# A cross-attention and ternary feed-forward kernel on Trainium2: one row scaling moved to GpSimd, filling products added, and every engine's list placed anew

## Chip, cores and metric

One core of a Trainium2 chip runs the whole kernel. The metric is the time of one execution in microseconds (us), lower is better. All engines of the core run their own instruction lists in order and meet only through semaphores.

## The reference, cut to what matters

```python
x = x + mha(layernorm(x), ctx, ctx)        # x (4, 256, 256), ctx (4, 64, 256), 16 heads, causal mask
n = layernorm(x)
# bit_linear(x, w): rows of x quantised to 8 bits by their largest value, w to {-1, 0, 1} by its mean absolute value
h = silu(bit_linear(n, w_gate)) * bit_linear(n, w_up)      # 256 -> 1024
h = rms_norm(h, ln_weight)
x = x + bit_linear(h, w_down)                              # 1024 -> 256
```

The mask lets query i see keys up to i - 192. The first 192 queries of each batch see none, all their scores are equal, and their attention is the mean of the context. Only the last 64 queries of each batch need scores.

## The kernel before, in words

The 1024 rows of x are eight tiles of 128. Tiles 0 to 3 are the first 128 rows of each batch, tiles 4 and 5 rows 128 to 191 of two batches each, tiles 6 and 7 the last 64 queries of two batches each, which alone have real attention.

**Front, attention.** TensorE transposes the keys (`keys_t`, L911) and the normalised queries (`queries_t`, L923). ScalarE writes the keys apart by head (`keys_out`, L444) and the queries (`queries_out`, L458). `scores(0)` and `scores(1)` (L946) fill four banks; VectorE's `soften(i)` (L664) masks a bank and takes the row maxima, TensorE subtracts them (`centre`, L961), ScalarE takes `exp` (L486), TensorE transposes the probabilities (`p_fill`, L990), ScalarE copies them out (`p_out`, L491), and `weigh` (L1019) multiplies them with the values. VectorE's `attend` (L714) divides and adds, for tiles 6 and 7.

**Front, rows.** For tiles 0 to 3 TensorE adds the mean of the context (`context_means`, L933) and x (`add_rows`, L940); ScalarE copies the sum out (`y_out`, L452). `pair_means` (L968) does the same for tiles 4 and 5. VectorE takes the statistics (`tile_stats`, L731), GpSimd the inverse deviation (`rows_rstd`, L340) and the normalised rows (`normalise`, L349), VectorE their largest values (`quantise_rows`, L696), GpSimd scales and rounds them (`scale_rows`, L361), TensorE transposes them in float16 (`x_fill`, L1008), and VectorE or ScalarE copies them out (`rows_t`, L706 and L496). Tiles go in pairs, the groups 0 to 3 or xA to xD.

**Front, weights.** Each of the three matrices (m = GATE, UP, DOWN) is loaded in halves of 512 KB on SyncE's queue, in the order gate 0, gate 1, up 0, up 1, x of tiles 4 and 5, down 0, down 1, `lnw`. `abs_sum(m, k)` (L464) on ScalarE sums the absolute values of a half; the first, gate 0, is `abs_first` (L658) on VectorE. `mean(m)` (L980) on TensorE sums over partitions, `weight_scale(m)` (L674) on VectorE takes the reciprocal. Then half 0 is scaled on ScalarE (`scale_weight`, L474) and half 1 on VectorE (L684), both are rounded on GpSimd (`round_weight`, L369), transposed on TensorE (`w_fill(m, k)`, L997) and clipped while copied out (`weight_t`, L690 and L480).

**Feed-forward, for each tile t.** `project(GATE, t)` and `project(UP, t)` (L1034) on TensorE; `silu(t)` (L511) on ScalarE; `hidden(t)` (L740) on VectorE makes `us`, the product; `weigh_h(t)` (L375) on GpSimd multiplies by the norm's weights to `hw`; `square(t)` (L519) on ScalarE sums the squares, `rms(t)` (L390) on GpSimd takes their root; `largest(t)` (L750), `denominator(t)`, `invert(t)` on VectorE give the factor `rec2`; `scale_h(t)` (L538) on ScalarE multiplies `hw` by it and rounds to `hr`; `h_fill(t)` (L1055) on TensorE transposes `hr`; `h_out(t)` copies it out, on VectorE for tiles 2, 3, 5 and 7 (L775), else on ScalarE (L529); `down(t)` (L1065) on TensorE; `finish(t)` (L785) on VectorE adds the residual; then the store. Of tile 7 the second halves of `weigh_h` and `scale_h` are VectorE's (`weigh_last`, L794, `scale_last`, L803).

**What sets the order.** The lists at the end of each engine's section are written out by hand, one call a line, and an engine never passes over a call that waits. All transposes go through two PSUM banks in turn, by the list `FILLS`: fill n can't begin until the reader of fill n - 2 is done (`begin`, L896, `READ`). `hw` has three buffers, `hr` two, `us` three. `warm(n)` (L904) lets TensorE multiply zeros by zeros n times, 512 columns each; nothing reads the result. `row_factors(g)` (L503), `up_factors` (L384) and `down_factor(t)` (L769) are small preparations.

Of the kernel before, what the change touches and what calls it, by code (L numbers as in the profile page):

```python
# [5 lines left out]
ALU = mybir.AluOpType  # L6
# [17 lines left out]
MAGIC16 = MAGIC + 0x6600  # L24


def xattn_bitnet_ffn(nc: bass.Bass, x: bass.AP, ctx_kv: bass.AP, w_gate: bass.AP, w_up: bass.AP,
# [28 lines left out]
    FILLS = ["kT", "qT", "mean0", "mean1", "w00", "w01", "p0", "w10", "w11", "p1", "mean2", "xA", "p2", "p3",  # L56
             "xB", "w20", "xC", "w21", "h0", "h1", "xD", "h2"]
    FILLS += [f"h{t}" for t in range(3, T)]
    WARM = [9, 2, 2, 1, 2]

    with ExitStack() as stack:
# [141 lines left out]
        hr_ready = sem("hr_ready")  # L203
# [34 lines left out]
        def group_of(t):  # L238
            return [i for i, (a, n) in enumerate(GROUPS) if a <= t][-1]

# [49 lines left out]
        def _(pool):  # L290
# [84 lines left out]
            def weigh_h(t):  # L375

                n = I if t < T - 1 else I // 2
                pool.wait_ge(s_lnw, 16)
                pool.wait_ge(us_ready, t + 1)
                if t >= 3:  # L380
                    pool.wait_ge(hr_ready, t - 2)
                pool.tensor_tensor(hw[:, t % 3, 0:n], us[:, t % 3, 0:n], lnw[:, 0:n], ALU.mult).then_inc(hw_ready, 1)  # L382

# [17 lines left out]
            up_factors()  # L401
            normalise(0)
            round_weight(UP, 1)
# [5 lines left out]
            normalise(2)  # L409
            scale_rows(1)  # L410
            round_weight(DOWN, 1)
            scale_rows(2)
            weigh_h(0)
            round_weight(DOWN, 0)
            weigh_h(1)
            rms(0)
            rms(1)
            weigh_h(2)
            rms(2)
            rows_rstd(4, PAIRS + 6, 2)  # L420
# [6 lines left out]
            weigh_h(5)  # L427
            rms(5)
            weigh_h(6)
            rms(6)  # L430
            weigh_h(7)
            rms(7)

        @block.scalar
        def _(act):
# [102 lines left out]
            def scale_h(t):  # L538
# [4 lines left out]
                if t >= 2:  # L543
                    filled(act, f"h{t - 2}")
                act.activation(hr[:, t % 2, 0:n], hw[:, t % 3, 0:n], ACT.Copy, bias=MAGIC16,  # L545
                               scale=rec2[:, t, 0:1]).then_inc(hr_ready, 1)
# [8 lines left out]
            keys_out()  # L555
            queries_out()
            abs_sum(GATE, 1)
            abs_sum(UP, 0)
            y_out(0)
            abs_sum(UP, 1)  # L560
            scale_weight(GATE)
            exp(0)
            y_out(1)
            scale_weight(UP)
            abs_sum(DOWN, 0)
            exp(1)
            weight_t(GATE)
            p_out(0)
            y_out(2)
            abs_sum(DOWN, 1)  # L570
            weight_t(UP)
            exp(2)
            row_factors(0)
            p_out(1)
            exp(3)
            load_table(ACT.Silu, 1)
            silu(0)
            p_out(2)
            p_out(3)
            row_factors(1)  # L580
            silu(1)
            scale_weight(DOWN)
            silu(2)
            square(0)
            row_factors(2)
            silu(3)
            square(1)
            square(2)
            rows_t(2)
            scale_h(0)  # L590
            scale_h(1)
            h_out(0)
            silu(4)
            weight_t(DOWN)
            square(3)
            silu(5)
            h_out(1)
            square(4)
            rows_t(3)
            row_factors(3)  # L600
            scale_h(2)
            silu(6)
            square(5)
            scale_h(3)
            silu(7)
            square(6)
            scale_h(4)
            square(7)
            scale_h(5)
            h_out(4)  # L610
# [9 lines left out]
        def _(dve):  # L620
# [173 lines left out]
            def weigh_last():  # L794
# [4 lines left out]
                dve.wait_ge(hr_ready, t - 2)  # L799
# [15 lines left out]
            soften(0)  # L815
            weight_scale(GATE)
            scale_weight(GATE)
            tile_stats(0)
            soften(1)
            weight_scale(UP)  # L820
            tile_stats(2)
            weight_t(GATE)
            scale_weight(UP)
            soften(2)
            quantise_rows(0)
            soften(3)
            weight_t(UP)
            tile_stats(4)
            quantise_rows(1)
            weight_scale(DOWN)  # L830
            rows_t(0)
# [5 lines left out]
            largest(0)  # L837
            hidden(2)
            weight_t(DOWN)
            largest(1)  # L840
            denominator(0)
            denominator(1)
            invert(0)
            attend()
            invert(1)
            pair_stats()
            hidden(3)
            largest(2)
            down_factor(0)
            hidden(4)  # L850
            denominator(2)
# [5 lines left out]
            hidden(5)  # L857
            down_factor(2)
            denominator(3)
            finish(1)  # L860
            invert(3)
            largest(4)
            h_out(2)
            denominator(4)
            hidden(6)
            largest(5)
            h_out(3)
            invert(4)
            hidden(7)
# [3 lines left out]
            down_factor(3)  # L873
            denominator(6)
            finish(2)
            invert(6)
            weigh_last()
            down_factor(4)
            largest(7)
            h_out(5)  # L880
            denominator(7)
            finish(3)
            invert(7)
            finish(4)
            scale_last()
            down_factor(5)
            finish(5)
            h_out(7)
            down_factor(6)
            finish(6)  # L890
            down_factor(7)
# [3 lines left out]
        def _(pe):  # L895
# [159 lines left out]
            def h_fill(t):  # L1055
                dst = begin(f"h{t}")[:, :].bitcast(F16)
                pe.wait_ge(hr_ready, t + 1)
# [26 lines left out]
            context_means(0)  # L1084
            queries_t()
            context_means(1)
            scores(0)
            add_rows(0)
            mean(GATE)
            add_rows(1)  # L1090
            centre(0)
            scores(1)
            mean(UP)
            w_fill(GATE, 0)
            w_fill(GATE, 1)
            centre(1)
            p_fill(0)
            pair_means()
            w_fill(UP, 0)
            w_fill(UP, 1)  # L1100
# [74 lines left out]
```

## Time and profile before

| | us |
|---|---|
| median of 3 runs | 72.48 |
| lowest and highest | 72.36, 73.59 |
| the profiled execution | 72.45 |
| its span in the trace | 70.7 |
| TensorE busy | 57.6 (81%) |
| ScalarE busy | 53.5 (76%) |
| VectorE busy | 53.4 (76%) |
| GpSimd busy | 47.5 (67%) |

The profile comes from one execution. Its span runs from the first to the last thing recorded; what the metric has beyond it lies around the span. In rows PE is TensorE (PEld its weight loads), ACT is ScalarE, DVE VectorE, POOL GpSimd, SP SyncE, and L12 is line 12 of the kernel.

### The profile page before, as it was taken

What the parts mean: (1) busy time and instruction counts of PE and PEld (TensorE: products, weight loads), DVE (VectorE), ACT (ScalarE), POOL (GpSimd) and SP (SyncE); (2) the same over time, 40 slices, a digit from 0 to 9 for tenths busy, and PEclk for the clock granted to TensorE, in tenths of its full rate; (3) what the DMA queues carried; (4) which work ended last, traced back from release to release, by engine and by line L of the source; (5) the groups of instructions that cost most, each with busy time, mean ns of one, the idle gap of its engine ahead of it and who ended that gap; (6) DMA issues with size and microseconds to landing.
All of it is one profiled execution on the core that took longest, in us unless ns stands there. A gap on an engine that the chain in (4) does not pass through costs nothing. (4 is left out here: it accounts for less than half of the span.)

```text
span 70.7 us, 1371 instructions
## 1 busy us (share of the span) xinstructions
PE 57.6 (81%) x433; PEld 32.7 (46%) x437; DVE 53.4 (76%) x121; ACT 53.5 (76%) x78; POOL 47.5 (67%) x79
## 2 busy tenths in 40 slices
PE   3997959999899398499889968795789979499910
PEld 1316151553674265365138923371645544367900
DVE  1002391099999999868698999999999999993940
ACT  0710938649799977989999999999999999957000
POOL 4886800005889999999999898999999899000000
PEclk9999999999999999999999999999999999999999
DMA  0599999999300000000000000000220000204143
GB/s 0 155 261 284 349 347 348 315 338 412 158 0 9 0 0 0 5 0 0 0 5 5 9 0 0 0 0 0 74 70 5 9 0 0 74 0 137 28 122 84
DMA packets 5414, 6.37 MB, mean 90 GB/s; under 512 B 416, under 2 KB 5024, under 8 KB 5408
## 3 DMA queue, kind: packets, MB, share of 16 engines
q1 hardware_dynamic: 4672, 5.64, 25.8%
q10 hardware_dynamic: 736, 0.66, 3.7%
q8 instruction: 3, 0.05, 0.3%
q14 instruction: 3, 0.02, 0.1%
HBM read 5.24 MB, written 1.05 MB: 89 GB/s over the span
## 5 line engine op out<-in xcount | busy, mean ns | idle before, releaser
L382 POOL TENSOR_TENSOR hw<-us,lnw 128x1024 f32<-128x1024 f32 (+1 forms) x8 | 17.8, 2227 | 0.5 <-ACT hr L545 0.5
L1051 PE MATMUL wide<-w_t,n_xt 128*128 128x512 bf16 x61 | 15.2, 380 | 2.4 <-DVE us L747 1.1
L372 POOL TENSOR_SCALAR wtern<-wraw 128x1024 bf16<-128x1024 f32 x6 | 6.2, 1045 | 8.0 <-DVE wraw L687 7.9
L747 DVE SCALAR_TENSOR_TENSOR us<-wide,inv_s,sg 128x1024 f32<-128x1024 f32 x8 | 10.2, 1281 | 0.8 <-ACT sg L516 0.6
L755 DVE TENSOR_REDUCE hmax<-hw 128x1 f32<-128x1024 f32 x8 | 9.7, 1214 | 0.4 <-POOL hw L382 0.3
L1051 PEld LDWEIGHTS wide<-w_t,n_xt 128*128 128x128 bf16 x64 | 5.5, 97 | 8.7 <-DVE us L747 2.1
L516 ACT ACTIVATE sg<-wide,cg 128x1024 f32<-128x1024 f32 x8 | 8.9, 1113 | 0.2
L545 ACT ACTIVATE hr<-hw,rec 128x1024 f32<-128x1024 f32 (+1 forms) x8 | 8.7, 1092 | 0.3 <-DVE rec L767 0.2
L526 ACT ACTIVATE junk<-us 128x1025 f32<-128x1025 f32 x8 | 8.4, 1056 | 0.0
L1078 PE MATMUL acc<-w_t,n_ht 128*128 128x256 bf16 x64 | 8.1, 272 | 0.3 <-ACT n_ht L534 0.3
L909 PE MATMUL wide<-zeros 128*128 128x512 bf16 x18 | 6.3, 505 | 1.3 <-DVE zeros L640 1.2
L1078 PEld LDWEIGHTS acc<-w_t,n_ht 128*128 128x128 bf16 x64 | 5.9, 97 | 2.4 <-issue 1.3
L1061 PE MATMUL ring<-ident,hr 128*128 128x128 f16 x64 | 4.9, 218 | 2.0 <-ACT hr L545 2.0
L1061 PEld LDWEIGHTS ring<-ident,hr 128*128 128x128 f16 x64 | 3.8, 97 | 4.2 <-issue 4.1
L358 POOL TENSOR_SCALAR xn<-ys,negmean,rstd 128x256 f32<-128x256 f32 x8 | 5.3, 668 | 0.4
L471 ACT ACTIVATE junk<-wraw 128x1024 f32<-128x1024 f32 x5 | 5.2, 1049 | 0.2 <-DMA wraw<-in_L_ffn_w_up_dram 0.2
L449 ACT ACTIVATE k_bd<-ring,lane 128x512 f32<-128x512 f32 x4 | 2.4, 688 | 3.2 <-PE ring L919 3.2
L791 DVE SCALAR_TENSOR_TENSOR xs<-acc,cd,ys 128x256 f32<-128x256 f32 x8 | 3.8, 477 | 1.2 <-PE acc L1078 1.1
L534 ACT ACTIVATE n_ht<-ring 128x1024 bf16<-128x1024 f16 x4 | 4.1, 1018 | 0.8 <-PE ring L1061 0.8
L393 POOL TENSOR_TENSOR den<-sumsq,half 128x1 f32<-128x1 f32 x8 | 4.3, 541 | 0.3 <-ACT junk L526 0.3
L1005 PE MATMUL ring<-identb,wtern 128*128 128x128 bf16 x48 | 3.3, 219 | 1.4 <-POOL wtern L372 1.1
L442 ACT ACT_TABLE_LOAD x2 | 2.6, 1283 | 2.2 <-issue 2.2
(100 smaller groups left out, 112.5 us busy)
## 6 DMA issues: line engine op xcount, KB each, us to landing
wraw<-in_L_ffn_w_gate_dram SPq DMA_DIRECT2D x2, 512.0 KB, 6.9
wraw<-in_L_ffn_w_up_dram SPq DMA_DIRECT2D x2, 512.0 KB, 8.9
wraw<-in_L_ffn_w_down_dram SPq DMA_DIRECT2D x2, 512.0 KB, 8.1
xs<-in_x_dram SPq DMA_DIRECT2D x1, 512.0 KB, 5.6
lnw<-in_L_ffn_ln_weight_dram SPq DMA_DIRECT2D x1, 512.0 KB, 9.2
out_dram<-xs SPq DMA_DIRECT2D x4, 128.0 KB, 1.7
xs<-in_x_dram SPq DMA_DIRECT2D x3, 128.0 KB, 7.2
ctxs<-in_ctx_dram SPq DMA_DIRECT2D x1, 256.0 KB, 3.8
```

Source lines behind the costliest of these rows:

```text
L358: pool.tensor_scalar(xn[:, t, :], ys[:, t, :], negmean[:, t:t + 1], rstd[:, PAIRS + t:PAIRS + t + 1], ALU.add, ALU.mult).then_inc(xn_ready, 1)
L372: pool.tensor_scalar(wtern[m][:, n * k:n * (k + 1)], wraw[m][:, n * k:n * (k + 1)], 1.0, -MAGIC, ALU.mult, ALU.add).then_inc(wt_ready, 1)
L382: pool.tensor_tensor(hw[:, t % 3, 0:n], us[:, t % 3, 0:n], lnw[:, 0:n], ALU.mult).then_inc(hw_ready, 1)
L516: act.activation(sg[:, k % 2, :], gate_ps[:, :], ACT.Silu, scale=cg[:, k:k + 1]).then_inc(silu_ready, 1)
L526: act.activation(junk[:, t % 2, 0:I + 1], us[:, t % 3, 0:I + 1], ACT.Square, scale=FLOOR, accum_out=sumsq[:, t:t + 1]).then_inc(sq_ready, 1)
L545: act.activation(hr[:, t % 2, 0:n], hw[:, t % 3, 0:n], ACT.Copy, bias=MAGIC16, scale=rec2[:, t, 0:1]).then_inc(hr_ready, 1)
L747: dve.scalar_tensor_tensor(us[:, t % 3, 0:I], up_ps[:, :], inv_s[:, t:t + 1], sg[:, t % 2, :], ALU.mult, ALU.mult).then_inc(us_ready, 1)
L755: dve.tensor_reduce(hmax[:, t:t + 1], hw[:, t % 3, :], AX.X, ALU.max, apply_absolute_value=True).then_inc(hmax_ready, 1)
L909: pe.matmul(y_ps[1], zeros[:, 0:P], zeros[:, :], start=True, stop=True)
L1051: last = pe.matmul(ps[:, 512 * j:512 * (j + 1)], n_xt[:, t, h, :], w_t[m][:, h, 512 * j:512 * (j + 1)], start=(h == 0), stop=(h == HH - 1))
L1061: last = pe.transpose(dst[:, P * c:P * (c + 1)], low16(hr[:, t % 2, P * c:P * (c + 1)]), ident16[:, :])
L1078: last = pe.matmul(acc_ps[t % 2][:, 0:D], n_ht[:, t % 2, c, :], w_t[DOWN][:, c, :], start=(c == 0), stop=(c == C - 1))
```

## The change

GpSimd gets a `scale_h` of its own, called for tile 4 only, and ScalarE's list loses that call. The semaphore `hr_ready` is split in two, one for each engine that scales, and `scaled(t)` tells a reader which of the two to wait for, and up to which count. The first `warm` has 10 products in place of 9, and a `warm` of 2 is put between `context_means(0)` and `queries_t`. The lists of all four engines and `FILLS` are reordered. Nothing else that is computed changes.

```diff
     GATE, UP, DOWN = range(3)
-    FILLS = ["kT", "qT", "mean0", "mean1", "w00", "w01", "p0", "w10", "w11", "p1", "mean2", "xA", "p2", "p3",
-     "xB", "w20", "xC", "w21", "h0", "h1", "xD", "h2"]
+    FILLS = ["kT", "qT", "mean0", "mean1", "w00", "p0", "w01", "w10", "w11", "xA", "mean2", "p1", "xB", "p2",
+     "p3", "xC", "h0", "w20", "w21", "h1", "xD", "h2"]
     FILLS += [f"h{t}" for t in range(3, T)]
-    WARM = [9, 2, 2, 1, 2]
+    WARM = [10, 2, 2, 1, 2]
     with ExitStack() as stack:
 def sb(name, shape, dt=F32):
...
 rec_ready = sem("rec_ready")
 hwd_ready = sem("hwd_ready")
 hrd_ready = sem("hrd_ready")
-hr_ready = sem("hr_ready")
+hra_ready = sem("hra_ready")
+hrp_ready = sem("hrp_ready")
 nhta_ready = sem("nhta_ready")
 nhtd_ready = sem("nhtd_ready")
 down_ps = sem("down_ps")
...
 def group_of(t):
     return [i for i, (a, n) in enumerate(GROUPS) if a <= t][-1]
+ON_POOL = [4]
+def scaled(t):
+    mine = t in ON_POOL
+    return (hra_ready, hrp_ready)[mine], sum((u in ON_POOL) == mine for u in range(t + 1))
 def weight_blocks(m, k):
...
         pool.wait_ge(s_lnw, 16)
         pool.wait_ge(us_ready, t + 1)
         if t >= 3:
-            pool.wait_ge(hr_ready, t - 2)
+            pool.wait_ge(*scaled(t - 3))
         pool.tensor_tensor(hw[:, t % 3, 0:n], us[:, t % 3, 0:n], lnw[:, 0:n], ALU.mult).then_inc(hw_ready, 1)
+    def scale_h(t):
+        pool.wait_ge(rec_ready, t + 1)
+        pool.wait_ge(hw_ready, t + 1)
+        if t >= 2:
+            filled(pool, f"h{t - 2}")
+        pool.tensor_scalar(hr[:, t % 2, :], hw[:, t % 3, :], rec2[:, t, 0:1], MAGIC16, ALU.mult,
+                           ALU.add).then_inc(hrp_ready, 1)
     def up_factors():
...
     round_weight(GATE, 1)
     round_weight(GATE, 0)
     rows_rstd(1, PAIRS, 2)
-    up_factors()
+    round_weight(UP, 1)
     normalise(0)
-    round_weight(UP, 1)
     round_weight(UP, 0)
...
     normalise(2)
+    up_factors()
     scale_rows(1)
-    round_weight(DOWN, 1)
     scale_rows(2)
     weigh_h(0)
-    round_weight(DOWN, 0)
+    rms(0)
     weigh_h(1)
-    rms(0)
     rms(1)
+    round_weight(DOWN, 1)
     weigh_h(2)
     rms(2)
+    round_weight(DOWN, 0)
     rows_rstd(4, PAIRS + 6, 2)
     normalise(3)
     weigh_h(3)
...
     weigh_h(4)
     rms(4)
     weigh_h(5)
+    weigh_h(6)
     rms(5)
-    weigh_h(6)
+    scale_h(4)
     rms(6)
+    rms(7)
     weigh_h(7)
-    rms(7)
 @block.scalar
 def _(act):
...
         if t >= 2:
             filled(act, f"h{t - 2}")
         act.activation(hr[:, t % 2, 0:n], hw[:, t % 3, 0:n], ACT.Copy, bias=MAGIC16,
-                       scale=rec2[:, t, 0:1]).then_inc(hr_ready, 1)
+                       scale=rec2[:, t, 0:1]).then_inc(hra_ready, 1)
     def store_odd(t):
...
     load_table(ACT.Exp, 0)
     keys_out()
+    abs_sum(GATE, 1)
     queries_out()
-    abs_sum(GATE, 1)
     abs_sum(UP, 0)
+    scale_weight(GATE)
+    abs_sum(UP, 1)
     y_out(0)
-    abs_sum(UP, 1)
-    scale_weight(GATE)
+    y_out(1)
+    abs_sum(DOWN, 0)
     exp(0)
-    y_out(1)
     scale_weight(UP)
-    abs_sum(DOWN, 0)
+    p_out(0)
+    weight_t(GATE)
+    abs_sum(DOWN, 1)
+    y_out(2)
+    row_factors(0)
     exp(1)
-    weight_t(GATE)
-    p_out(0)
-    y_out(2)
-    abs_sum(DOWN, 1)
+    exp(2)
     weight_t(UP)
-    exp(2)
-    row_factors(0)
-    p_out(1)
     exp(3)
     load_table(ACT.Silu, 1)
+    row_factors(1)
     silu(0)
+    p_out(1)
+    silu(1)
+    square(0)
     p_out(2)
     p_out(3)
-    row_factors(1)
-    silu(1)
+    row_factors(2)
+    silu(2)
+    square(1)
     scale_weight(DOWN)
-    silu(2)
-    square(0)
-    row_factors(2)
+    scale_h(0)
     silu(3)
-    square(1)
     square(2)
     rows_t(2)
-    scale_h(0)
     scale_h(1)
     h_out(0)
     silu(4)
+    square(3)
     weight_t(DOWN)
-    square(3)
+    h_out(1)
     silu(5)
-    h_out(1)
-    square(4)
-    rows_t(3)
     row_factors(3)
     scale_h(2)
+    rows_t(3)
+    square(4)
     silu(6)
-    square(5)
     scale_h(3)
     silu(7)
+    square(5)
     square(6)
-    scale_h(4)
     square(7)
+    h_out(4)
     scale_h(5)
-    h_out(4)
     scale_h(6)
     h_out(6)
     scale_h(7)
...
         t = T - 1
         dve.wait_ge(s_lnw, 16)
         dve.wait_ge(us_ready, T)
-        dve.wait_ge(hr_ready, t - 2)
+        dve.wait_ge(*scaled(t - 3))
         dve.tensor_tensor(hw[:, t % 3, I // 2:I], us[:, t % 3, I // 2:I], lnw[:, I // 2:I],
                           ALU.mult).then_inc(hwd_ready, 1)
...
     query_stats()
     queries()
     abs_first()
-    soften(0)
     weight_scale(GATE)
     scale_weight(GATE)
+    soften(0)
+    soften(1)
     tile_stats(0)
-    soften(1)
     weight_scale(UP)
+    scale_weight(UP)
+    weight_t(GATE)
     tile_stats(2)
-    weight_t(GATE)
-    scale_weight(UP)
     soften(2)
     quantise_rows(0)
     soften(3)
+    tile_stats(4)
     weight_t(UP)
-    tile_stats(4)
     quantise_rows(1)
+    rows_t(0)
     weight_scale(DOWN)
-    rows_t(0)
     scale_weight(DOWN)
...
     largest(0)
+    denominator(0)
+    invert(0)
     hidden(2)
+    largest(1)
+    attend()
+    denominator(1)
+    pair_stats()
+    invert(1)
+    hidden(3)
+    down_factor(0)
+    largest(2)
     weight_t(DOWN)
-    largest(1)
-    denominator(0)
-    denominator(1)
-    invert(0)
-    attend()
-    invert(1)
-    pair_stats()
-    hidden(3)
-    largest(2)
-    down_factor(0)
+    denominator(2)
     hidden(4)
-    denominator(2)
     down_factor(1)
...
     finish(0)
-    hidden(5)
-    down_factor(2)
     denominator(3)
     finish(1)
+    hidden(5)
     invert(3)
+    h_out(2)
+    down_factor(2)
     largest(4)
-    h_out(2)
+    hidden(6)
+    down_factor(3)
     denominator(4)
-    hidden(6)
-    largest(5)
     h_out(3)
     invert(4)
+    largest(5)
     hidden(7)
...
     invert(5)
-    down_factor(3)
+    weigh_last()
     denominator(6)
+    invert(6)
     finish(2)
-    invert(6)
-    weigh_last()
     down_factor(4)
+    finish(3)
+    h_out(5)
     largest(7)
-    h_out(5)
     denominator(7)
-    finish(3)
     invert(7)
+    scale_last()
     finish(4)
-    scale_last()
     down_factor(5)
+    down_factor(6)
     finish(5)
     h_out(7)
-    down_factor(6)
+    down_factor(7)
     finish(6)
-    down_factor(7)
     finish(7)
 @block.tensor
...
     def h_fill(t):
         dst = begin(f"h{t}")[:, :].bitcast(F16)
-        pe.wait_ge(hr_ready, t + 1)
+        pe.wait_ge(*scaled(t))
         if t == T - 1:
             pe.wait_ge(hrd_ready, 1)
         for c in range(C):
...
     warm(WARM[0], zeros_ready, 1)
     keys_t()
     context_means(0)
+    warm(WARM[1], const_pe, 2)
     queries_t()
+    mean(GATE)
+    scores(0)
     context_means(1)
-    scores(0)
     add_rows(0)
-    mean(GATE)
     add_rows(1)
+    mean(UP)
+    w_fill(GATE, 0)
     centre(0)
     scores(1)
-    mean(UP)
-    w_fill(GATE, 0)
-    w_fill(GATE, 1)
     centre(1)
     p_fill(0)
+    w_fill(GATE, 1)
     pair_means()
     w_fill(UP, 0)
+    centre(2)
     w_fill(UP, 1)
-    centre(2)
     centre(3)
-    p_fill(1)
+    x_fill(0)
     mean(DOWN)
-    x_fill(0)
     project(GATE, 0)
     project(UP, 0)
-    p_fill(2)
-    p_fill(3)
+    p_fill(1)
     project(GATE, 1)
     x_fill(1)
+    p_fill(2)
     project(UP, 1)
+    p_fill(3)
     project(GATE, 2)
     project(UP, 2)
-    project(GATE, 3)
-    w_fill(DOWN, 0)
     weigh(0)
     x_fill(2)
     weigh(1)
-    w_fill(DOWN, 1)
+    project(GATE, 3)
     project(UP, 3)
     h_fill(0)
     project(GATE, 4)
+    w_fill(DOWN, 0)
     project(UP, 4)
+    w_fill(DOWN, 1)
+    h_fill(1)
     project(GATE, 5)
     down(0)
-    h_fill(1)
+    down(1)
     project(UP, 5)
     x_fill(3)
-    down(1)
+    h_fill(2)
     project(GATE, 6)
-    h_fill(2)
     project(UP, 6)
     project(GATE, 7)
-    down(2)
     h_fill(3)
     project(UP, 7)
+    down(2)
     down(3)
...
     h_fill(6)
+    down(5)
     warm(5, silu_ready, T)
-    down(5)
     h_fill(7)
     down(6)
     down(7)
```

## Rows read from the trace of the kernel before

**Rows 1.** The page's table of slices: busy tenths in 40 slices of the span

```profile
DVE  1002391099999999868698999999999999993940
ACT  0710938649799977989999999999999999957000
POOL 4886800005889999999999898999999899000000
```

**Rows 2.** The chain that ended last: start us, us, what

```profile
65.29 0.45 PE ring L1061 x8
```

**Rows 3.** Busy windows (ScalarE two, VectorE, GpSimd): length, busy us (instructions), clock

```profile
30.42:44.29 13.87, 13.46 (x19) 1.00 0.01 2
44.29:55.09 10.80, 10.80 (x16) 1.00 0.07 24
...
31.66:56.84 25.18, 23.74 (x45) 1.00 0.04 12
...
33.21:55.36 22.15, 21.13 (x22) 1.00 0.04 13
```

**Rows 4.** Timeline of GpSimd: start us, us, instruction, [idle ahead <-releaser]

```profile
16.71 2.17 POOL L372 TENSOR_SCALAR wtern<-wraw 128x1024 bf16<-128x1024 f32 x2 [7.89 <-DVE wraw L687]
...
22.20 2.06 POOL L372 TENSOR_SCALAR wtern<-wraw 128x1024 bf16<-128x1024 f32 x2
...
26.64 0.93 POOL L366 TENSOR_SCALAR xn<-xn,s_x 128x256 f32<-128x256 f32 x2
```

**Rows 5.** Timeline of TensorE, the front and the last transposes

```profile
1.24 4.02 PE L909 MATMUL wide<-zeros 128*128 128x512 bf16 x9 [1.24 <-DVE zeros L640]
...
6.79 2.07 PE L937 MATMUL wide<-ctxs,avg 128*128 128x512 f32 x2
9.65 1.11 PE L930 MATMUL ring<-ident,qn 128*128 128x128 f32 x4 [0.79 <-DVE qn L655]
...
12.40 1.58 PE L954 MATMUL acc<-k_bd,q_t 64*64 64x256 f32 x16
...
14.88 0.50 PE L986 MATMUL ring<-absum,fillN 128*128 128x1 f32 x4
...
17.14 1.09 PE L954 MATMUL wide<-k_bd,q_t 64*64 64x256 f32 x16
...
65.12 0.61 PE L1061 MATMUL ring<-ident,hr 128*128 128x128 f16 x8
```

**Rows 6.** Timeline of VectorE, the front and the last reduction

```profile
14.09 0.75 DVE L670 COPY_PREDICATED_SCALAR acc<-masked,mval 128x512 f32 x1 [3.27 <-PE acc L954]
...
15.49 0.15 DVE L676 TENSOR_SCALAR wmean<-ring 128x1 f32<-128x1 f32 x1
...
15.87 0.75 DVE L687 TENSOR_SCALAR wraw<-wraw,wscale 128x1024 f32<-128x1024 f32 x1
...
60.90 1.22 DVE L755 TENSOR_REDUCE hmax<-hw 128x1 f32<-128x1024 f32 x1
```

**Rows 7.** SyncE's issues, and issue to landing of the first two

```profile
3.17 1.06 SPq L264 DMA_DIRECT2D wraw<-in_L_ffn_w_gate_dram  x2
...
DMA to landing us min/median/max: 6.4/6.9/7.4
```

**Rows 8.** Timeline of ScalarE, the front

```profile
10.80 0.60 ACT L461 ACTIVATE q_t<-ring 128x512 f32<-128x512 f32 x1 [1.42 <-PE ring L930]
11.30 1.05 ACT L471 ACTIVATE junk<-wraw 128x1024 f32<-128x1024 f32 x1
...
15.08 0.60 ACT L455 ACTIVATE ys<-wide 128x512 f32<-128x512 f32 x1 [1.31 <-PE wide L943]
...
30.42 1.12 ACT L516 ACTIVATE sg<-wide,cg 128x1024 f32<-128x1024 f32 x1
```

**Rows 9.** GpSimd's prices: mean ns by form, then a line's min/median/max ns

```profile
L366 POOL TENSOR_SCALAR xn<-xn,s_x 128x256 f32<-128x256 f32 x8 | 3.7, 473 | 0.0
...
L358 POOL TENSOR_SCALAR xn<-ys,negmean,rstd x8: 544/550/1083, 20.6 to 45.1; 128x256 f32<-128x256 f32 x8
```

## The prediction, made before the changed kernel ran

> **What bounds the kernel now.** I read the page's table of slices first [rows 1]: VectorE, ScalarE and GpSimd show 9s almost throughout the second and third quarter of the span, so in the middle three engines are full at once and none alone is the bound. The chain that ended last covers only the tail; its step before the final down products is the last fill of transposes [rows 2]. Busy time by windows shows how full the middle is [rows 3]: ScalarE is busy 13.46 of 13.87 us between silu(0) and silu(4) and 10.80 of 10.80 from there to silu(7); VectorE 23.74 of 25.18 between hidden(0) and hidden(7); GpSimd 21.13 of 22.15 between weigh_h(0) and weigh_h(6). A new order inside the middle can win little. What can move the end is that the middle starts earlier, that instructions leave an engine, and the tail. The front is where engines wait: GpSimd idles 7.9 us ahead of its first rounding at 16.71 [rows 4].
>
> The sum is made against the profiled execution: 72.45 us with a span of 70.7, so 1.75 lie around it. The median of the runs is 72.48, no correction. A measurement of this kernel tells some 2%, 1.45 us, from no change: faster means under 71.0.
>
> **Front, gate weights.** GpSimd starts at 16.71 because VectorE scaled that half only at 15.87, and that because mean(GATE) ran on TensorE at 14.88, behind context_means(1), scores(0) and add_rows(0), and the scaling stood behind soften(0) [rows 5, 6]. In the new lists: the second half of the gate weights is issued at 3.67 and lands 7.4 later [rows 7], at 11.1. Its abs_sum now stands on ScalarE ahead of queries_out, in a hole of 1.42 [rows 8]; it waits for the transfer and is done at 12.3 (1.05 and the accumulator's read). mean(GATE), next on TensorE, takes 0.50: 12.8. The two small operations take 0.38 (15.49 to 15.87), the scaling 0.75: 13.95. GpSimd starts 2.75 earlier. The other half: abs_sum(UP,0) 12.7 to 13.75, then ScalarE's scaling, some 1.1 as for silu's form, to 14.9. Both roundings are done at 16.05; now 18.88.
>
> The price: queries_out moves from 10.80 to 12.2, and all of ScalarE's list is queued behind the wait, though nothing else of it had its data sooner. scores(0) starts at 12.8 in place of 12.40. At the higher TensorE level it takes 1.09, as scores(1) at 17.14, where it took 1.58 [rows 5], so it ends at 13.9 as now. soften(0) and soften(1) follow at once, 1.4 each (14.09 to 15.49), to 16.7.
>
> **Front, rows and up weights.** context_means(1), add_rows(0) and add_rows(1) now follow scores(0), about 0.95 each (under half of the 2.07 at 6.79): add_rows(0) ends near 15.7, ScalarE is free of abs_sum(UP,1) at 15.85, and y_out(0) moves from 15.08 to 15.85. tile_stats(0) ends at 17.6, and an idle time returns on GpSimd: 16.05 to 17.65. rows_rstd(1) with normalise(0) takes 3.3 now (18.88 to 22.20), about 2.4 without up_factors and without 0.53 of contention [rows 9]; the two up halves add 2.1: 22.2 (now 24.26). From there to the end of scale_rows(0) the steps are the same, 24.26 to 27.57, 3.3: 25.5. Of the 2.75 won, 2.05 are left. up_factors moves behind normalise(2); its readers, the squares, come after 30. VectorE is in quantise_rows(1) until 26.4, so rows_t(0) runs then, project(GATE,0) at 26.85 and silu(0) at 27.9, against 30.42. ScalarE, whose list has the same steps (p_out(1), 0.5, goes behind silu(0), row_factors(1), 0.2, ahead of it), is ready at 27.4. hidden(0) also waits for quantise_rows(2) and starts at 29.3, against 31.66. The front has won 2.3 to 2.5.
>
> **Filling products.** WARM[0] goes from 9 to 10, and two more stand in front of the queries, 0.45 each (4.02 for nine). Durations show TensorE at the lower level (1.2 GHz) at 6.79, where the pair took twice what such products take later, and until inside scores(0) [rows 5]. The rise to 2.4 GHz came there, after a run without a gap from 9.65, ahead of which it had idled 0.79. The two products fill that gap and cost at most 0.1 (8.86 to 9.75, the queries ready at 9.65); the tenth ends at 5.7, inside the wait for the context that the keys have. But the new order opens another gap, from about 10.7 to 12.3. I take it that the level is high from scores(0) on. The Trainium skill ("TensorE: Matmul & The Clock Gate", Part 1: The HAM clock gate) says that activity releases the clock and idleness takes it back; by it the filled gap helps and the opened one harms, which is rival B.
>
> **Middle, by totals.** ScalarE from silu(0) to silu(4) has the work of now plus p_out(1), less row_factors(1): 27.9 + 13.87 + 0.3 = 42.1 (now 44.29). To silu(7) it loses square(5), 1.04: 42.1 + 9.76 = 51.9 (now 55.09). VectorE: 29.3 + 25.18, and 0.2 for down_factor(3), is 54.7 for hidden(7); walked step by step 54.5 (now 56.84). GpSimd starts weigh_h(0) when hidden(0) is done, 30.6; plus 22.15, plus the down half that now stands ahead (1.04), less rms(5) (0.5) and most of its 1.0 of waits: weigh_h(6) at 52.5, against 55.36. TensorE is late twice for a buffer or a round, by 0.2 at most. So 2.3 is carried through, by every engine.
>
> **scale_h(4) on GpSimd.** ScalarE loses 1.04. GpSimd gains a 128x1024 float32 scaling with a pointer scalar that the trace doesn't show. From below 1.04 (a rounding, of 2.17 for two); from above four of the nearest form, scale_rows with 473 ns for 256 columns [rows 9], 1.89. Since four instructions count the fixed part four times, I take 1.3. Contention comes on top where VectorE scales in SBUF at the same time: normalise's 550 ns form took up to 1083. The Trainium skill ("GPSIMD Engine Reference", 1. Specifications) has the two contend when VectorE is in a two-port mode or reads two SBUF inputs. By it 1.3 holds, since VectorE runs a reduction then; beside a scaling it would be near 2.6.
>
> **Tail.** weigh_h(6) ends at 54.9, rms(5) 55.4, scale_h(4) 56.7. ScalarE (its steps take 0.9 to 1.1 each) does square(5) and square(6), waits for us7, square(7) 55.75 to 56.8, then h_out(4), which waits for the fill of h4: 57.4 to 58.4. scale_h(5) ends at 59.4, scale_h(6) at 60.5, h_out(6) at 62.4. On VectorE h_out(5) now stands ahead of largest(7) and blocks it until the fill of h5 is there at 60.05: h_out(5) 0.6, largest(7) 1.22, until 61.9 (now 62.12 [rows 6]), small steps, scale_h(7) on ScalarE 62.3 to 63.0. The five filling products behind down(5) end at 63.2, so the last transposes start at 63.2 against 65.12 [rows 5]. From there all is as now, 5.6: span 68.8. The removed 1.04 isn't seen: ScalarE idles as long (0.85 ahead of square(7), 0.6 ahead of h_out(4)). Sum: 70.7 - 68.8 = 1.9, and 72.45 - 1.9 = 70.55: forecast 70.6.
>
> **Rivals.** A, the forecast, 70.6. For it: the waits of the front are plain, and a full middle passes on what it gets. Its own range is 69.9 to 71.3. Chance 0.50.
> B, TensorE is still at the lower level at 12.3 and needs a run without a gap like that of 9.65 to 12.9 again, to 15.6: half of 3.3 us of work is lost, y_out(0) and all behind it are 1.6 late: 72.2, no change. For it: 4.02 us without a gap from 1.24 did not raise the level. Against it: the new stretch, from the keys to the end of the queries at 10.7, is longer. Chance 0.17.
> C, the slower one: the same place, but TensorE's short waits keep it low until 19. Half of 6.7 us is lost, 3.3: 73.9. It is slower than now when the rise comes after 16.1, as half of 3.8 is the 1.9 won. Against it: the present list has such waits after 13 and the level holds. Chance 0.08.
> D, scale_h(4) takes 2.6 on GpSimd; h_out(4) with scale_h(5) and scale_h(6) queued behind it on ScalarE, and h_out(5) with largest(7) on VectorE, are 1.3 late: 71.9. Chance 0.13.
> E, the fills come early enough that h_out(4) and h_out(5) never block; 2.3 and 1.04 are both kept: 69.1. Chance 0.12.
>
> **Range and chances.** Faster: E, four fifths of A, a little of B and D: 0.56. Slower: C, 0.08. Same: 0.36. The range runs from 69.4 to 72.4; it leaves out C and part of E, and holds both bounds of scale_h(4) (1.04 and 1.89 give 70.3 and 71.2).
>
> **What would show it.** Right: GpSimd's first rounding near 14.0, silu(0) near 27.9, silu(4) near 42.1, silu(7) near 51.9, scale_h(4) on GpSimd at about 55.4 for 1.3, the last transposes near 63.2; scores(0) of about 1.1. Wrong: scores(0) of 1.5 or more with context_means(1) of 1.9 behind it (B, C); a GpSimd scaling over 2 (D); abs_sum(GATE,1) well off 11.1; a lead that is there at silu(7) and gone at the last transposes, which would put the loss in the blocking order of the tail.

## The result: slower, and the profile after

| | before | changed |
|---|---|---|
| median, us | 72.64 (4 runs) | 73.87 (4 runs) |
| lowest and highest | 72.36, 73.59 | 73.29, 74.68 |
| profiled execution, its span | 72.45, 70.7 | 73.56, 71.8 |

The ratio is 1.0155, with a 95% interval from 1.0096 to 1.0213. The forecast was 70.6, faster, with a range from 69.4 to 72.4. A second set gave 74.13 (4 runs) beside 72.52 for the kernel before (8 runs). Ratios, here and below, leave out executions more than 1.5% above the fastest of their kernel, while medians take all, so that the two can differ a little.

The page's table of slices, changed kernel (tenths busy; PEclk is TensorE's granted clock in tenths), beside [rows 1]:

```profile
DVE  1000573359899899876899999999999999589930
ACT  0702915991895999997999999999999968948000
POOL 4877420074099999998999999999999999600000
PEclk9999999658999999999999999999999999999998
```

The middle is full as before, so the loss is not there. New is the 6, 5, 8 in the clock row: TensorE was granted half its clock for a while near 15 us. GpSimd has a 0 in its eleventh slice, after it had begun its roundings earlier than before.

The page's chain that ended last, by engine, in the kernel before and in the changed kernel, and two of its pieces near the end in the changed kernel (start us, us, what):

```profile
PE 15%; issue 5%; ACT 3%; DVE 1%; ACTq 0%
...
POOL 47%; PE 17%; DMA 11%; issue 8%; DVE 5%; ACT 4%; SPq 4%; POOLq 0%; ACTq 0%
...
58.32 1.12 POOL hr L398
59.58 0.62 PE ring L1078 x8
```

Before, the chain covers the tail alone. Now it goes back to the first transfers, and GpSimd has nearly half of the span: from the first row statistics at 19.72 to scale_h(4) at 58.32 almost every piece is GpSimd's. The call that was moved stands on it, ahead of the transposes of its tile.

TensorE in the front, changed kernel (start us, us, instruction, [idle ahead <-releaser]), beside [rows 5]:

```profile
1.24 4.45 PE L926 MATMUL wide<-zeros 128*128 128x512 bf16 x10 [1.24 <-DVE zeros L657]
...
6.57 1.13 PE L954 MATMUL wide<-ctxs,avg 128*128 128x512 f32 x2
7.53 0.59 PE L926 MATMUL wide<-zeros 128*128 128x512 bf16 x2
10.20 0.66 PE L947 MATMUL ring<-ident,qn 128*128 128x128 f32 x4 [2.07 <-DVE qn L672]
12.91 0.68 PE L1003 MATMUL ring<-absum,fillN 128*128 128x1 f32 x4 [2.05 <-ACT junk L489]
13.52 1.98 PE L971 MATMUL acc<-k_bd,q_t 64*64 64x256 f32 x16
15.43 1.71 PE L954 MATMUL wide<-ctxs,avg 128*128 128x512 f32 x2
16.98 1.88 PE L960 MATMUL wide<-xs,ident 128*128 128x512 f32 x4
...
66.26 0.61 PE L1078 MATMUL ring<-ident,hr 128*128 128x128 f16 x8
```

Busy time of TensorE by windows, changed kernel (window, length, busy (instructions), granted clock, DMA share, GB/s):

```profile
12.00:13.00 1.00, 0.09 (x1) 1.00 1.10 349
13.00:14.00 1.00, 1.00 (x9) 0.62 1.17 308
14.00:15.00 1.00, 1.00 (x16) 0.50 1.12 264
15.00:16.00 1.00, 1.00 (x9) 0.50 0.97 288
16.00:17.00 1.00, 1.00 (x3) 0.68 1.05 422
```

The level rose early: context_means(0) took 1.13 at 6.57 against 2.07 in [rows 5]. Then TensorE waited 2.07 for the queries, worked 0.66, and waited 2.05 for the sum over the gate half. The level fell at 13.3, just before scores(0) began, and the work from there to 16.6 ran at 1.2 GHz: scores(0) took 1.98, context_means(1) 1.71. add_rows, behind them, saw the high level again.

GpSimd and ScalarE, changed kernel, beside [rows 4, 8]:

```profile
14.86 2.06 POOL L380 TENSOR_SCALAR wtern<-wraw 128x1024 bf16<-128x1024 f32 x2 [5.48 <-DVE wraw L704]
19.72 0.19 POOL L351 TENSOR_SCALAR vpe<-mv 128x2 f32<-128x2 f32 x1 [2.81 <-DVE mv L655]
20.00 1.23 POOL L354 TENSOR_TENSOR rstd<-vpe,mhalf 128x2 f32<-128x2 f32 x1
...
33.29 2.37 POOL L390 TENSOR_TENSOR hw<-us,lnw 128x1024 f32<-128x1024 f32 x1 [0.25 <-DVE us L764]
...
58.30 1.13 POOL L398 TENSOR_SCALAR hr<-hw,rec 128x1024 f32<-128x1024 f32 x1
```

```profile
11.61 1.06 ACT L489 ACTIVATE junk<-wraw 128x1024 f32<-128x1024 f32 x1 [2.45 <-DMA wraw<-in_L_ffn_w_gate_dram]
12.67 0.58 ACT L479 ACTIVATE q_t<-ring 128x512 f32<-128x512 f32 x1
...
18.04 0.60 ACT L473 ACTIVATE ys<-wide 128x512 f32<-128x512 f32 x1 [1.68 <-PE wide L960]
...
30.59 1.09 ACT L534 ACTIVATE sg<-wide,cg 128x1024 f32<-128x1024 f32 x1
```

GpSimd starts its roundings 1.85 earlier (14.86 for 16.71), and then waits 2.81 for the statistics of the first rows, which wait for y_out(0): 18.04 in place of 15.08. silu(0) comes at 30.59, as late as before (30.42).

Busy time by windows for ScalarE (two), VectorE and GpSimd, changed kernel, beside [rows 3]: from silu(0) to silu(4) and on to silu(7), from hidden(0) to hidden(7), from weigh_h(0) to weigh_h(6).

```profile
30.59:44.64 14.05, 13.41 (x20) 1.00 0.01 2
44.64:54.98 10.34, 10.00 (x15) 1.00 0.08 25
...
31.86:57.47 25.61, 24.24 (x48) 1.00 0.04 12
...
33.29:55.47 22.18, 21.71 (x21) 1.00 0.04 13
```

The stretches have about the forecast's lengths: 14.2, 9.8, 25.2 and 21.9. From weigh_h(0) to the last transposes it is 66.26 - 33.29 = 32.97; forecast were 63.2 - 30.6 = 32.6.

### The profile page after: what moved, and what is told of

It is laid out like the page before. It is cut to its first block, busy times and chain, and to the rows that moved or that the text cites. A ratio compares the mean times of both kernels' runs of the same rounds, so it can differ in the third digit from the quotient of the medians.

```text
span 71.8 us, 1376 instructions
## 1 busy us (share of the span) xinstructions
PE 57.1 (80%) x435; PEld 33.2 (46%) x440; DVE 53.6 (75%) x121; ACT 52.4 (73%) x77; POOL 49.2 (69%) x80
## 3 DMA queue, kind: packets, MB, share of 16 engines
HBM read 5.24 MB, written 1.05 MB: 88 GB/s over the span
## 4 chain that ended last, share of the span: by engine, by line
POOL 47%; PE 17%; DMA 11%; issue 8%; DVE 5%; ACT 4%; SPq 4%; POOLq 0%; ACTq 0%
POOL hw L390 22%; DMA wraw<-in_L_ffn_w_gate_dram 11%; POOL xn L366 7%; PE acc L1095 5%; POOL rstd L354 5%; POOL wtern L380 4%; PE ring L1078 3%; POOL den L410 3%; PE acc L971 3%; POOL xn L374 3%; PE wide L954 2%; DVE us L764 2%; ACT junk L489 2%; ACT hr L563 2%; POOL hr L398 2%
## 5 line engine op out<-in xcount | busy, mean ns | idle before, releaser
L926 PE MATMUL wide<-zeros 128*128 128x512 bf16 x21 | 7.3, 499 | 1.3 <-DVE zeros L657 1.2
L563 ACT ACTIVATE hr<-hw,rec 128x1024 f32<-128x1024 f32 (+1 forms) x7 | 7.5, 1088 | 0.0
L366 POOL TENSOR_SCALAR xn<-ys,negmean,rstd 128x256 f32<-128x256 f32 x8 | 4.8, 606 | 0.4
L410 POOL TENSOR_TENSOR den<-sumsq,half 128x1 f32<-128x1 f32 x8 | 4.9, 612 | 0.3 <-ACT junk L544 0.2
L926 PEld LDWEIGHTS wide<-zeros 128*128 128x128 bf16 x22 | 2.5, 119 | 4.7 <-issue 2.8
L651 DVE BATCH_NORM_STATS2 st<-xs 128x6 f32<-128x256 f32 x2 | 0.8, 417 | 4.8 <-DMA xs<-in_x_dram 4.8
L354 POOL TENSOR_TENSOR rstd<-vpe,mhalf 128x2 f32<-128x2 f32 x5 | 4.0, 809 | 0.4
```

The source lines that it names most:

```text
L366: pool.tensor_scalar(xn[:, t, :], ys[:, t, :], negmean[:, t:t + 1], rstd[:, PAIRS + t:PAIRS + t + 1], ALU.add, ALU.mult).then_inc(xn_ready, 1)
L926: pe.matmul(y_ps[1], zeros[:, 0:P], zeros[:, :], start=True, stop=True)
```

## The experiments

Twelve experiments ran, e11 with the changed kernel itself, each beside the kernel before on the same chip. "Last transposes" is the start of the last h_fill. Times of kernels on one chip are compared; steps are read from profiles. The granted clock is the mean over a whole execution.

**The front's level (e1 to e3).** In e1 context_means(1) goes back into TensorE's wait, in e2 nothing moves and the wait is filled, and e3 is the kernel before with the change's fills.

```diff
 e1, TensorE's list of the changed kernel
 queries_t()
+context_means(1)
 mean(GATE)
 scores(0)
-context_means(1)
 e2, TensorE's list of the changed kernel
 queries_t()
+warm(9)
 mean(GATE)
 e3, the kernel before
-WARM = [9, 2, 2, 1, 2]
+WARM = [10, 2, 2, 1, 2]
 context_means(0)
+warm(WARM[1], const_pe, 2)
 queries_t()
```

> The changed kernel with context_means(1) put back between the queries and mean(GATE) on TensorE; all else as changed. Theory K (the front's lead is lost because TensorE falls to 1.2 GHz after two waits and the row sums stand behind scores(0)): scores(0) takes 1.1 in place of 1.98, y_out(0) starts near 16.0 in place of 18.04, silu(0) near 28.6 in place of 30.59, and the time falls from 73.9 to about 71.9. Rival W (the late landing of the gate half, or GpSimd's fill, sets the pace): y_out(0) is earlier but silu(0) moves by less than 0.5 and the time stays over 73.2.

> The changed kernel with nine more filling products between the queries and mean(GATE), nothing moved. It changes TensorE's level alone. Theory K: the level holds, scores(0) takes 1.1, context_means(1) 1.0, y_out(0) starts near 16.5, 1.6 earlier, and the time is about 72.3. Rival W: 73.2 or more. If the level falls all the same, scores(0) stays at 1.98 and nothing moves.

> The kernel before with only the filling products of the change (ten, and two ahead of the queries). If these raise the level early by themselves, context_means(0) takes 1.1 in place of 2.07 and context_means(1) 1.0 in place of 1.91, scores(0) starts near 11.6 in place of 12.40, and the time is 72.5 less 0.3 to 1.0. If the level's rise falls as it will from run to run, it is the same as before within 0.3.

| | time (runs) | before, same chip | ratio, 95% | y_out(0) | silu(0) | weigh_h(0) | last transposes |
|---|---|---|---|---|---|---|---|
| e1 | 72.36 (10) | 72.39 (19) | 0.9988, 0.9946 to 1.0029 | 15.69 | 28.37 | 31.50 | 64.41 |
| e2 | 72.74 (10) | 72.39 | 1.0043, 1.0000 to 1.0086 | 16.28 | 28.82 | 31.88 | 64.79 |
| e3 | 71.55 (4) | 72.39 | 0.9890, 0.9829 to 0.9952 | 14.00 | 29.75 | 32.53 | 64.44 |
| changed | 73.87 (4) | 72.64 (4) | 1.0155, 1.0096 to 1.0213 | 18.04 | 30.59 | 33.29 | 66.26 |

TensorE in e2:

```profile
9.94 0.66 PE L947 MATMUL ring<-ident,qn 128*128 128x128 f32 x4 [1.58 <-DVE qn L672]
10.44 2.11 PE L926 MATMUL wide<-zeros 128*128 128x512 bf16 x9
12.72 0.58 PE L1003 MATMUL ring<-absum,fillN 128*128 128x1 f32 x4 [0.18 <-ACT junk L489]
13.23 1.09 PE L971 MATMUL acc<-k_bd,q_t 64*64 64x256 f32 x16
14.26 1.13 PE L954 MATMUL wide<-ctxs,avg 128*128 128x512 f32 x2
```

Nine products that nobody reads keep the level: scores(0) takes 1.09 again. Everything from y_out(0) on is 1.4 to 1.8 earlier than in the changed kernel, and at the last transposes 1.47 of it is left. That compares two profiled executions; the medians differ by 1.1. e1 gets 1.85 there, the rest by order. Theory K holds for the level and its size; e1 stayed 0.5 over its forecast of 71.9. Theory W falls. In e3 the fills alone gain 1.1% on the old lists, where no second wait follows them: scores(0) began at 10.96, not at 12.40. All its four runs had a granted clock of 0.997 or more. In part that is luck: e7 below has the same TensorE list in the front, and six of its ten runs had 0.976 or less; its profiled execution fell at 10.9, behind one long wait, of 1.93.

So with the level held in most runs the new order is still no faster than the old one: e2 has 72.74 and e1 72.36, e3 71.55, on one chip.

**Is the fall by chance? (e11.)** The changed kernel once more.

> The changed kernel itself, beside the others on this chip. If the fall of TensorE's level belongs to its order, its granted clock is under 0.98 in every run, as in its first four, and its time is 73.3 to 74.2, 1.2 to 1.7 over e1_means_in_gap. If the fall came by chance in those four, some runs have a clock of 1.0 and a time of about 72.3.

74.13 (4 runs) beside 72.52 (8 runs); clocks 0.976, 0.953, 0.954, 0.975, and 0.972, 0.951, 0.972, 0.953 in the first set. It fell in eight of eight executions. Of e1's ten, six had 0.999 or more, of e2's ten eight had 0.995 or more. The waits in e1 are 1.72 and 1.17 long; its four others took 72.7 to 75.0. So moving context_means(1) shortens the wait but does not secure the level. Nor does the level fall at one place: in e4 below, whose front is that of the changed kernel, it fell at 11.4, inside the second wait, and came back at 18.2, with y_out(0) at 19.04.

**The tail (e4, e5, e6).** e4 is the changed kernel, e5 is e1, both with scale_h(4) back on ScalarE and the old order from silu(6) on ScalarE, weigh_h(5) on GpSimd, hidden(7) on VectorE and the last warm on TensorE; e6 is e1 with h_out(5) behind largest(7).

```diff
 e4 and e5
-ON_POOL = [4]
+ON_POOL = []
 weigh_h(5)
-weigh_h(6)
 rms(5)
-scale_h(4)
+weigh_h(6)
 rms(6)
...
 e6, VectorE's list
 finish(3)
-h_out(5)
 largest(7)
+h_out(5)
```

> The changed kernel with the tail of the lists (from silu(6) on ScalarE, hidden(7) on VectorE, weigh_h(5) on GpSimd) and scale_h(4) on ScalarE as before; the front stays changed. Theory T (the new tail costs about 1.2, because h_out(4), h_out(5) block their engines): silu(7) near 56.0 with square(5) ahead of it, last transposes near 65.0 in place of 66.26, time about 72.7. Rival: the tail is neutral, as scale_h(4) leaves ScalarE, and undoing it costs up to 1.0: 74 or more.

> e1_means_in_gap (the changed kernel with context_means(1) back in the gap, 72.36) with the old tail and scale_h(4) on ScalarE; both should hold TensorE's level alike. Theory T (the new tail costs): from silu(6) to the last transposes 13.1 as in the kernel before, in place of 13.53, time about 71.9. Rival N (the new tail with its scaling on GpSimd gains, and the loss lies in the middle): 13.9 to 14.1 as in e4_tail_undone, time about 72.8.

> e1_means_in_gap with h_out(5) put behind largest(7) on VectorE, nothing else. In e1 largest(7) starts at 61.82, behind h_out(5), which waits until 61.21; its data from GpSimd are there at 60.43. If that block is what the tail pays, largest(7) starts at 60.5, the last transposes start 0.4 to 1.0 earlier than 64.41, and the time falls by 0.4 to 0.9. Rival: h_out(5) then comes at 61.6, down(5) and h_out(6) behind it move by 0.4, and the time stays within 0.2.

e4: 74.78 (4 runs), ratio 1.0283 (1.0218 to 1.0348). From silu(6) to the last transposes it takes 67.77 - 53.73 = 14.04; the changed kernel 66.26 - 52.73 = 13.53, the kernel before 65.12 - 52.00 = 13.12. So behind the new middle the new tail is 0.5 better than the old one, and theory T falls. e5 is inconclusive: its profiled execution had a clock of 0.931, with a second low stretch in the tail itself (69.83 - 54.30 = 15.53), and its four runs spread from 72.91 to 77.17. e6: 72.20 (10 runs), ratio 1.0006 (0.9952 to 1.0061). largest(7) started at 60.62, 1.2 earlier than in e1, and the last transposes at 64.54 (64.41 in e1): nothing came of it, as the expectation's rival has it. The chain that ended last in e1 does not pass through largest(7): it goes from scale_h(4) on GpSimd through the transposes and h_out(4) to scale_h(5) and scale_h(6) on ScalarE.

**scale_h(4) alone (e7).** The old lists with e3's fills, and the one call moved.

```diff
 ScalarE's list
 square(6)
-scale_h(4)
 square(7)
 GpSimd's list
 weigh_h(6)
+scale_h(4)
 rms(6)
```

> The kernel before with the filling products (71.55 by itself) and scale_h(4) alone moved to GpSimd, behind weigh_h(6); no other list changed. ScalarE loses 1.04 ahead of square(7), GpSimd gains 1.13 ahead of rms(6) and weigh_h(7). Theory G (GpSimd is the late engine in the tail): weigh_h(7) starts near 58.9 in place of 57.76, the time rises by 0.3 to 1.1. Rival S (ScalarE is): the time falls by 0.3 to 1.0.

72.35 (10 runs), ratio 0.9989 (0.9953 to 1.0024). GpSimd did it in 1.12 and began weigh_h(7) at 58.99. From silu(6) to the last transposes: 64.82 - 51.70 = 13.12, exactly what e3 and the kernel before take. By the profile neither theory holds: on the old lists the call can stand on either engine. The total is 0.8 over e3's 71.55, as theory G has it, but the two differ in the level: six of e7's ten runs had a clock of 0.976 or less, none of e3's four, and the profiled execution's y_out(0) was at 14.79 against 14.00. The level need not be all of it: e7's four runs with 0.994 or more took 71.54 to 72.49, e3's four 71.04 to 72.17. A small cost of the move is not excluded.

**Where the front's lead goes (e8, e9, e10, e12).** e8 has e1's front and the old lists from silu(0) on. e9 and e10 are e1 with one instruction more. e12 is e8 with the rows ahead.

```diff
 e9 against e1, GpSimd's list
 scale_rows(2)
+pool.memset(pad[:, :], 0.0)
 weigh_h(0)
 e10 against e1, ScalarE's list
 silu(0)
+act.wait_ge(s_lnw, 16)
+act.activation(pad[:, :], lnw[:, :], ACT.Copy)
 p_out(1)
 e12 against e8, ScalarE's list
 scale_weight(GATE)
+y_out(0)
 abs_sum(UP, 1)
-y_out(0)
 VectorE's list
 soften(0)
+tile_stats(0)
 soften(1)
-tile_stats(0)
 GpSimd's list
 rows_rstd(1, PAIRS, 2)
+normalise(0)
 round_weight(UP, 1)
-normalise(0)
 TensorE's list
 queries_t()
+warm(4)
 context_means(1)
```

> The front of e1_means_in_gap up to silu(0), hidden(0), scale_rows(1) and project(GATE, 0), and from there the lists of the kernel before (p_out(1) and its fill moved behind silu(0)), scale_h(4) on ScalarE. Theory M (the front's lead of 2.05 at silu(0) is lost by the new middle and tail order): the lead reaches the end, last transposes near 63.4, time about 70.9. Rival F (GpSimd's lead at weigh_h(0) is only 0.7 for equal work, and the full middle goes at its pace): silu(0) near 28.4, but weigh_h(3) near 44.9 and the time 71.6 to 72.0.

> e1_means_in_gap with one more instruction on GpSimd, a memset of 1024 columns (about 1.0) ahead of weigh_h(0). Theory G (from weigh_h(0) on GpSimd sets the pace of the new lists, which is why the early silu(0) gained nothing): all of it arrives, weigh_h(3) at 45.5 in place of 44.50, last transposes 1.0 later than e1's 64.41. Rival A (ScalarE or VectorE sets it): less than half arrives.

> e1_means_in_gap with one more activation of 1024 columns (about 1.04) on ScalarE behind silu(0). Theory G: less than half of it arrives, weigh_h(3) moves by under 0.5 and the last transposes by under 0.5. Rival A: weigh_h(3) and the last transposes move by 0.9 to 1.04, as ScalarE is full.

> e8_new_front_old_rest with the rows ahead in the front: y_out(0) before abs_sum(UP,1) on ScalarE, tile_stats(0) between soften(0) and soften(1) on VectorE, normalise(0) before round_weight(UP,1) on GpSimd, and four filling products ahead of context_means(1). Theory G: GpSimd's wait of 1.62 at 18.04 shrinks to under 0.4, weigh_h(0) starts near 31.3 in place of 32.45, the last transposes near 63.2 in place of 64.30, time about 70.9. Rival: the up weights are then late, silu(0) moves behind 29 and the time stays at 71.9.

| | time (runs) | ratio, 95% | silu(0) | weigh_h(0) | weigh_h(3) | last transposes |
|---|---|---|---|---|---|---|
| before | 72.37 (26); 72.52 (8) | | 30.42 | 33.21 | 45.64 | 65.12 |
| e1 | 72.36 (10) | 0.9988, 0.9946 to 1.0029 | 28.37 | 31.50 | 44.50 | 64.41 |
| e8 | 71.96 (10) | 0.9965, 0.9933 to 0.9996 | 28.55 | 32.45 | 44.83 | 64.30 |
| e12 | 71.78 (5) | 0.9909, 0.9874 to 0.9944 | 29.16 | 31.88 | 44.98 | 64.46 |
| e9 | 74.04 (2) | | 30.67 | 34.17 | 47.17 | 67.99 |
| e10 | 73.22 (2) | 1.0113, 1.0061 to 1.0166 | 29.64 | 32.28 | 45.79 | 65.72 |

The kernel before had 72.37 on the chip of e8, 72.52 on that of e9, e10 and e12.

e8: theory M falls. silu(0) is 1.87 earlier than before, weigh_h(3) and the last transposes only 0.8. This fits F, and so did e1 (its 1.71 at weigh_h(0) is 0.67 for equal work, since a rounding of 1.04 was still to be done there). e9 and e10 both fell to the low level in the front, so only differences inside them count. GpSimd in e1 (first two rows), in e9 (next three) and in e10 (the last):

```profile
31.50 2.37 POOL L390 TENSOR_TENSOR hw<-us,lnw 128x1024 f32<-128x1024 f32 x1 [0.27 <-DVE us L764]
44.50 2.35 POOL L390 TENSOR_TENSOR hw<-us,lnw 128x1024 f32<-128x1024 f32 x1
...
33.25 0.95 POOL L430 MEMSET pad<- 128x1024 f32 x1
34.17 2.36 POOL L391 TENSOR_TENSOR hw<-us,lnw 128x1024 f32<-128x1024 f32 x1
47.17 2.36 POOL L391 TENSOR_TENSOR hw<-us,lnw 128x1024 f32<-128x1024 f32 x1
...
41.84 0.54 POOL L411 TENSOR_TENSOR den<-sumsq,half 128x1 f32<-128x1 f32 x1 [0.40 <-ACT junk L545]
```

From hidden(0) to weigh_h(3) e1 takes 14.43 (30.07 to 44.50), e9 15.04 (32.13 to 47.17) and e10 14.94 (30.85 to 45.79). In e9 all of the 0.61 is there at weigh_h(0), which starts 2.04 behind hidden(0) in place of 1.43; the rest of the 0.95 added fell mostly into the wait of 0.27 that e1 has there. From weigh_h(0) to weigh_h(3) both take 13.00 (e2 12.99, the changed kernel 13.07), and none of them shows a wait on GpSimd. So in the new lists theory G holds for this stretch: GpSimd sets the pace, and what delayed it in e9 arrived in full. e10 shows how close ScalarE is behind it: of 1.05 added there 0.5 arrives, 0.40 of it as GpSimd's wait for a sum of squares. The page's chains say the same (GpSimd has 46% of the span in e1 and e2). e9's end can't be read, as its level was low again from 45.3 to 48.7.

e12 has the old lists there, and in them GpSimd does wait. weigh_h(0) came 0.57 earlier than in e8, and GpSimd's wait in the front shrank from 1.62 to 0.47, but silu(0) was 0.61 later; behind weigh_h(0) GpSimd then waited 0.35 and 0.60 for ScalarE, and the end did not move.

Step by step the profiles add up. From weigh_h(0) to weigh_h(3) the new lists take 13.00 with one rounding of 1.04 more than the old ones, which take 12.43: a gain of 0.47 for equal work. From weigh_h(3) to the last transposes the new lists take 19.90 to 19.92 (changed, e1, e2), the old ones 19.47 or 19.48 (before, e3, e8, e12): a loss of 0.43. The new middle and tail together are worth nothing.

e12 is the best of the versions whose level was at 1.0 in every run (5 of 5): 71.78, 0.9% under the kernel before. e3, the old lists with only the fills, is as good within the intervals. Of the executions with a granted clock of 0.99 or more, the means are 71.58 for e3 (4), 71.74 for e12 (5) and 71.84 for e8 (7), but 72.10 for e1 (6), 72.15 for e6 (9) and 72.63 for e2 (8): with the level held, no new order beats the old lists with the fills.

## Why the prediction was wrong

| step | forecast | changed | e2, level held |
|---|---|---|---|
| GpSimd's first rounding | 13.95 | 14.86 | 14.57 |
| scores(0): start, length | 12.8, 1.1 | 13.52, 1.98 | 13.23, 1.09 |
| y_out(0) | 15.85 | 18.04 | 16.28 |
| silu(0) | 27.9 | 30.59 | 28.82 |
| weigh_h(0) | 30.6 | 33.29 | 31.88 |
| silu(4) | 42.1 | 44.64 | 43.17 |
| silu(7) | 51.9 | 54.98 | 53.50 |
| scale_h(4) on GpSimd: start, length | 55.4, 1.3 | 58.30, 1.13 | 56.83 |
| last transposes | 63.2 | 66.26 | 64.79 |
| span | 68.8 | 71.8 | 70.3 |

At the last transposes the forecast missed 3.06. The level is 1.47 of it (66.26 to 64.79, by e2), and 1.59 is still missing with the level held (64.79 to 63.2).

**The step that failed** is the sentence "I take it that the level is high from scores(0) on". The text had the new gap from 10.7 to 12.3, and named it as rival B with a chance of 0.17. The place was right and the mechanism half so: the level had not stayed low, it had risen by 6.57 and fell again behind two waits. The price I gave it, 1.6, is about what it cost: 1.41 at weigh_h(0) and 1.47 at the end, by e2. B's time, 72.2, was missed all the same, as it starts from the 70.6 that the second term spoils. The error was the chance. The forecast filled the gap ahead of the queries in its head, but with the level high context_means(0) is over at 7.6 and two products at the high level last 0.6, not 0.9. The wait for the queries was therefore 2.07 long, not filled. I had priced the fills at the lower level and what they were to bring at the higher one. The Trainium skill ("TensorE: Matmul & The Clock Gate", Part 1: The HAM clock gate) has idleness take the clock back. The trace agrees, with 0.50 granted at 14 us behind waits of 2.07 and 2.05; the rule spoke against this change.

**A term too small:** the rest of the front. With the level held (e2), weigh_h(0) was still 1.28 later than forecast. 0.6 stood at the first rounding, and also at the row statistics that GpSimd waits for (18.25 in place of 17.65), since soften(0) and soften(1) ahead of them on VectorE are late by the same cause: in e2 the gate half's sum began at 11.43, not 11.1, as the transfer took 7.7 in place of 7.4 (7.9 in the changed kernel), and the hand-overs by TensorE and VectorE took the other 0.3. Another 0.5 is rows_rstd: its power of two columns took 1.23 in place of 0.71, beside VectorE's scaling in SBUF. I had applied this contention to normalise and to the large scaling, but not to an instruction of two columns, which it slows as much. The rest is small and was not taken apart. This alone would have given 72.45 - (70.7 - 70.3) = 72.05 for e2's profiled execution, where it was 72.07 (the median of its ten runs is 72.74), so no change; the level made it slower.

**Right in size, not in the reason:** that the middle passes on what it gets and no more. From weigh_h(0) to the last transposes 32.97 against 32.6. But the forecast took three full engines and none alone as the bound, and in the new lists GpSimd comes first up to scale_h(4), by the chain and, as far as weigh_h(3), by e9, with ScalarE half a microsecond behind it.

**Right:** that scale_h(4) is cheap on GpSimd (1.13; bounds 1.04 and 1.89) and that its removal from ScalarE isn't seen: e7 shows 13.12 with and without it. The Trainium skill ("GPSIMD Engine Reference", 4.1 Engine selection) puts one-input work on GpSimd at roughly line rate; the trace agrees, 1.13 against ScalarE's 1.14 for the same form. But the call went to the engine that paces the new lists, and stands on the chain there. h_out(4) and h_out(5) blocked their engines as walked through (0.29 of idle time on ScalarE, 1.12 on VectorE). For h_out(5) e6 shows that this costs nothing further; h_out(4) is on the chain and was not tested alone.

Rivals D and E did not happen. The median, 73.87, meets rival C's 73.9, and that is luck: in the profiled execution the level was back at 16.6, not at 19, and half of the miss is the second term. A stretch near C's is on record, though, in e4's execution with the same front: low from 11.4 to 18.2, and y_out(0) 2.76 later than in e2.

**Where the lead goes:** five kernels with silu(0) between 28.37 and 29.75 (e1, e3, e6, e8, e12) all reach the last transposes between 64.30 and 64.54. The step that tells is weigh_h(0), not silu(0): counted for equal work, the lead over the kernel before is 0.67 there and 0.71 at the end in e1, 0.68 and 0.68 in e3, 0.76 and 0.82 in e8. Only e12 loses on the way, 1.33 and 0.66.

**Left open:** why the level falls in some executions of a kernel and not in others, and what scale_h(4) costs by its place on the chain: it was never put back on ScalarE alone in the new lists with the level held (e5, the nearest, can't be read).

## What to carry to other kernels

Before a reordering opens a wait on TensorE, add up its waits with the products at the level that the change itself brings: a fill sized at the low level lasts half as long at the high one. Put a wait's worth of fills, or useful products, into each wait, and look at the granted clock of several executions, not of one. A lead at an early step counts only for equal work: subtract what the new order has put off. And when several engines are nearly full, their totals don't tell which one sets the pace of a new order; here the chain that ended last did, and it ran through the engine that had been given more work.

## What was not expected

The granted-clock column of the kernel before reads 1.00 at 6 to 9 us, where its products took twice their later time (2.07 against 1.13 in the changed kernel): at the start durations tell the level and the column does not. The mean over an execution shares this: of the kernel before's 19 runs beside e1, eight had means of 0.968 to 0.976 and took 72.25 in the mean, eight had 0.996 or more and took 72.39. For that kernel a mean of 1.00 does not show that the level rose early. And a GpSimd instruction of two columns went from 0.71 to 1.23 beside a VectorE scaling of 1024 columns, here in the listing of that line of the changed kernel (min/median/max ns):

```profile
L354 POOL TENSOR_TENSOR rstd<-vpe,mhalf x5: 690/711/1232, 8.7 to 44.3; 128x2 f32<-128x2 f32 x5
```
